# Reordering key turns and a residual add in the attention, and node scores in the graph layers, of an eight-core decoder layer

### What is the reference?

```python
# x (4, 256, 256), ctx_512 (4, 256, 64)
def attn(x):                      # 16 heads of 16, rotary positions, causal
    q, k, v = rope(q), rope(k), v     # of x @ w_qkv.T + b_qkv
    attn = softmax(where(causal, -inf, q @ k.T * 0.25))
    return (attn @ v) @ w_out.T + b_out

def gat_layer(x, adj, W, a_self, a_neigh, b):   # 8 heads of 32, twice
    feat = einsum('nf,hfo->hno', x, W)
    e = leaky_relu(attn_self[:, :, None] + attn_neigh[:, None, :], 0.2)
    alpha = softmax(e + MASK_VAL * (1.0 - adj), axis=-1)
    return elu(einsum('hnm,hmo->hno', alpha, feat) + b)

x = layernorm(x + attn(x))
x = layernorm(x + gat_layer(gat_layer(ctx_512, x, ...), x, ...))   # x is the adjacency
x = layernorm(x + ffn(x))         # 16 experts of 176, top 4, and a shared one of 704
```

### Which lines change?

In the attention, steps 5 and 6 change places, so that the lower keys of tile 1 are turned before its upper queries; step 7 (the upper keys) is turned behind scores 3 on TensorE, and copied by ScalarE between the first two groups of exponentials. The mask of scores 2 no longer stands behind ScalarE's copies, and scores 2 wait for one copy fewer. GpSimd's addition of the output bias to the residual moves from ahead of its causal masks to behind the second of them. In the graph layers, the second layer's bias and node scores of tile 0 are issued ahead of the last turn of the first layer's weights, its features ahead of its self scores, and the fillers behind them go. VectorE copies the turned weights of the second own unit ahead of the first own reciprocals.

```diff
-        turns = (0, 1, 2, 3, 4, 5, 6, 7)
+        turns = (0, 1, 2, 3, 4, 6, 5, 7)
@@ gpsimd
-            pool.wait_ge(S["bias_loaded"], 16)
-            pool.wait_ge(S["xres_loaded"], 16)
-            for t in range(NT):
-                ins = pool.tensor_tensor(xres[:, t, :], xres[:, t, :], brow[:, 1, :], ALU.add)
-            ins.then_inc(S["xres_ready"], 1)
-
-
             for i in range(6):
                 pool.wait_ge(S["exp_done"], i + 1)
                 blocks = p0[:, 8 * i:8 * i + 8, :] if i < 2 else p1[:, 4 * (i - 2):4 * (i - 1), P:T]
                 pool.affine_select(blocks, blocks, [[0, 8 if i < 2 else 4], [1, P]], ALU.is_ge, 0.0, base=0,
                                    channel_multiplier=-1).then_inc(S["masked"], 1)
+                if i == 1:
+                    pool.wait_ge(S["bias_loaded"], 16)
+                    pool.wait_ge(S["xres_loaded"], 16)
+                    for t in range(NT):
+                        ins = pool.tensor_tensor(xres[:, t, :], xres[:, t, :], brow[:, 1, :], ALU.add)
+                    ins.then_inc(S["xres_ready"], 1)
@@ scalar
             high_part(1, k3, D, 1, "k3_hi")
-            for n in range(3, 8):
+            for n in (3, 4, 6, 5):
                 turned_parts(n)
             turned_maxima(0)
             numerators(0)
+            turned_parts(7)
             numerators(1)
@@ tensor
             scores(1)
-            turn_parts(5)
             pe.wait_ge(S["klo_dve"], 1)
             turn_parts(6)
-            turn_parts(7)
+            turn_parts(5)
             pe.wait_ge(S["smax_done"], 1)
+            mask_scores(2)
+            pe.wait_ge(S["qT_act"], 4)
+            scores(2)
             pe.wait_ge(S["qT_act"], 5)
-            mask_scores(2)
-            scores(2)
             turn_maxima(0)
             pe.wait_ge(S["sel_ready"], 1)
             scoresT(0)
             pe.wait_ge(S["smax_done"], 2)
             mask_scores(3)
             scores(3)
+            turn_parts(7)
             pe.wait_ge(S["exp_done"], 1)
             scoresT(1)
@@ tensor
             turn_weights(6)
             weigh_features(5, 0, 5)
+            bias_of_second(0)
+            second_nodes(0)
             turn_weights(7)
-            second_nodes(0)
             spread_sums(1)
             weigh_features(7, 0, 5)
+            second_features(0)
             second_self(0)
-            bias_of_second(0)
-            second_features(0)
-            keep_warm(WARM_TURN, 3)
             second_nodes(1)
             second_self(1)
             keep_warm(WARM_SPLIT, 5)
@@ vector
             turned_weights(UNITS)
+            turned_weights(UNITS + 1)
             own_reciprocals(0)
-            turned_weights(UNITS + 1)
             turned_weights(UNITS + 2)
             own_reciprocals(1)
```

### What does the profiler show before the change?

The page is one execution under the profiler, slowest core; times in us unless marked ns, Lnnn a source line. Parts: engine busy times, 40 slices in busy tenths (PEclk is TensorE's granted clock), DMA queues, the critical chain, the costliest instruction groups (busy, mean ns, idle before and its releaser), DMA issues.

```text
span 113.7 us, 2082 instructions; the slowest of 8 cores (112.4 to 113.7 us)
## 1 busy us (share of the span) xinstructions
PE 105.4 (93%) x775; PEld 76.1 (67%) x775; DVE 75.6 (66%) x205; ACT 64.6 (57%) x156; POOL 15.5 (14%) x29
## 2 busy tenths in 40 slices
PE   7999999889999999798999999999999999999950
PEld 2343686667776668465665476566999999999820
DVE  2203999665943798999568776389997597752221
ACT  3311464546775999996639952189765367016210
POOL 7000297033331202000000000120000000000000
PEclk9999999999999999999999999999999999999998
DMA  2999559999999999980000000000000000000001
GB/s 58 246 218 275 183 109 287 270 275 286 337 330 324 426 320 282 301 303 0 6 0 0 0 0 0 0 0 3 0 6 0 0 0 0 6 0 0 0 0 46
DMA packets 4095, 13.92 MB, mean 122 GB/s; under 512 B 821, under 2 KB 2229, under 8 KB 3958
## 3 DMA queue, kind: packets, MB, share of 16 engines
q1 hardware_dynamic: 3798, 13.27, 39.4%
q10 hardware_dynamic: 288, 0.52, 1.3%
HBM read 13.66 MB, written 0.13 MB: 121 GB/s over the span
## 4 chain that ended last, share of the span: by engine, by line
PE 60%; DVE 22%; ACT 13%; issue 2%; POOL 0%; DVEq 0%; ACTq 0%
PE PS L966 13%; PE PS L982 11%; PE PS L558 7%; ACT work L401 6%; PE PS L975 3%; ACT work L392 3%; PE PS L567 2%; PE PS L717 2%; DVE work L1020 2%; PE PS L672 2%; DVE negm L1052 2%; PE PS L707 2%; PE PS L627 2%; PE PS L680 1%; DVE work L1131 1%
## 5 line engine op out<-in xcount | busy, mean ns | idle before, releaser
L966 PE MATMUL PS<-w,spare 128*128 128x352 f32 x96 | 18.4, 338 | 0.2 <-DVE w L1088 0.2
L966 PEld LDWEIGHTS PS<-w,spare 128*128 128x128 f32 x96 | 15.7, 189 | 0.9 <-issue 0.4
L558 PE MATMUL PS<-const-bfloat16-1.0 128*128 128x512 bf16 x47 | 15.4, 454 | 0.8 <-PEq L1426 0.8
L982 PE MATMUL PS<-probs,work 128*128 128x256 f32 (+1 forms) x56 | 13.3, 381 | 0.0
L401 ACT ACTIVATE work<-work,gmin 128x256 f32<-128x256 f32 x24 | 12.0, 514 | 0.2
L982 PEld LDWEIGHTS PS<-probs,work 128*128 128x128 f32 (+1 forms) x56 | 10.2, 190 | 1.4 <-issue 0.3
L392 ACT ACTIVATE work<-PS,self 128x256 f32<-128x256 f32 x24 | 9.2, 495 | 3.2 <-PE PS L634 3.2
L1318 DVE SCALAR_TENSOR_TENSOR qk<-gy,comb,PS 128x176 f32<-128x176 f32 x20 | 7.0, 393 | 5.9 <-PE PS L966 5.9
L1131 DVE CUSTOM_DVE_ANT_0 work<-work,mk 128x256 f32<-128x256 f32 x24 | 9.0, 420 | 1.4 <-ACT work L392 1.4
L558 PEld LDWEIGHTS PS<-const-bfloat16-1.0 128*128 128x128 bf16 x47 | 5.1, 113 | 6.7 <-issue 4.7
L717 PE MATMUL PS<-con,work 128*128 128x128 f32 x48 | 7.8, 285 | 1.5 <-ACT work L401 1.3
(11 more groups left out here) (198 smaller groups left out, 191.8 us busy)
## 6 DMA issues: line engine op xcount, KB each, us to landing
probs<-in_wdown SPq DMA_DIRECT2D x1, 3584.0 KB, 14.9
wg_sb<-in_wgate SPq DMA_DIRECT2D x2, 1760.0 KB, 15.7
wu_sb<-in_wup SPq DMA_DIRECT2D x2, 1760.0 KB, 20.6
wqkv_sb<-in_wqkv ACTq DMA_DIRECT2D x2, 256.0 KB, 3.9
gw<-in_gatw SPq DMA_DIRECT2D x1, 371.0 KB, 6.8
xT_sb<-in_xT SPq DMA_DIRECT2D x2, 128.0 KB, 3.7
wqkv_sb<-in_wqkv SPq DMA_DIRECT2D x1, 256.0 KB, 6.4
x<-in_bvo SPq DMA_DIRECT2D x1, 256.0 KB, 6.7
```

Of the source, the lines that this page charges most:

```text
L558: pe.matmul(PS[:, bank, 0:cols], warm[:, 0:P], warm[:, 0:cols], start=True, stop=True, skip_group_check=True)
L966: mm = pe.matmul(PS[:, bank + c % 2, 0:CH], a, b, start=(n == 0), stop=(n == len(terms) - 1))
L982: mm = pe.matmul(PS[:, 4, 0:D], hidT[0:n, i, :], wd_sb[0:n, i, :], start=False, stop=(i == NHT - 1), skip_group_check=True)
```

### What were the times without the change?

| | |
|---|---|
| median of 3 runs | 115.36 us (115.14 to 115.6) |
| the profiled execution's own time | 115.45 us |
| its span on the slowest core | 113.7 us (cores 112.4 to 113.7) |
| TensorE matmul busy | 105.4 us (93%) |
| VectorE busy | 75.6 us (66%) |
| ScalarE busy | 64.6 us (57%) |
| GpSimd busy | 15.5 us (14%) |
| chain that ended last | PE 60%, DVE 22%, ACT 13%, issue 2% |
| granted TensorE clock, mean of each die | 0.998 and 0.995 of full speed |

### What did the forecast say?

The prediction took a chain of waits through TensorE, VectorE and ScalarE until 79 us as the bound. Attention 0.5 plus graph layers 1.1 minus 0.1 for the swapped copy gave 1.5 us, from 115.36 to 113.8 us, range 113.2 to 114.7.

### What happened to the run time?

Run time went down by 1.3%.

| | before | changed |
|---|---|---|
| median of 5 runs each | 115.17 us (115.1 to 115.6) | 113.74 us (113.64 to 113.92) |
| ratio, 95% interval | | 0.9873 (0.9853 to 0.9893) |
| span of the profiled execution, slowest core | 113.7 us | 112.0 us (cores 111.1 to 112.0) |
| TensorE matmul busy | 105.4 us | 103.9 us |
| granted clock, median core of each die | 0.998, 0.995 | 0.997, 0.999 |

The changed kernel is 1.3% faster by the ratio, which of 115.17 us is 1.46 us. Some executions of any of these kernels show a lower granted clock on one die and take longer; the ratios leave them out, while the medians further down count them. The chain behind the change is the same as before, only earlier: the second group of matmuls of the feed-forward's third chunk (`PE PS L966`), the first of the feed-forward that is on the chain, began at 79.40 us before and begins at 77.89 us now.

What follows compares the result with a forecast made beforehand.

Steps and rivals of the forecast that it cites:

- Everything until 79 us is on the chain, so a lead arrives: Whole kernel to 79 us: waits pass between TensorE, VectorE and ScalarE without DMA slack, so earlier work should reach the end.
- VectorE's low part of the upper keys (the subtraction that gives it) ends about 0.4 us sooner: Attention: with GpSimd's residual add moved, this VectorE step, 0.88 us beside it, should end about 0.4 us sooner.
- The mask of the third scores ahead of the wait for the copies brings 0.35 us more: Attention: the third scores' mask runs during ScalarE's copy of the lower keys instead of behind it, giving 0.35 us.
- The upper keys are turned in TensorE's wait for the exponentials, at no cost: Attention: TensorE turns the upper keys while it waits for the exponentials; no time was counted for it.
- The add's new place costs 0.25 us: Attention, near 27 us: GpSimd's add beside VectorE's node scores and maxima takes 0.25 us off the gain, an estimate.
- The node scores of tile 0 fit mostly in TensorE's 0.54 us wait: Graph layers, last turn: most of their 0.58 us fits in the wait for an exponential, winning 0.4 us before the weighing.
- Behind the ELU the second node scores wait only for TensorE: Graph layers, behind the weighing: with node scores, bias and fillers away, they follow tile 1's ELU, giving 0.7 us.
- VectorE's swapped copy costs under 0.1 us: Graph layers: the swapped order of VectorE's copy was estimated to cost under 0.1 us, and 0.1 us was subtracted.
- The way to lose that was named: Turns or feed-forward's start: TensorE at 1.2 GHz for some 3 us, giving about 116.5 us; chance of slower 0.04.

### Why the sum of the prediction was right, though terms of it were off

The measured outcome is 1.46 us or 1.3% faster (ratio 0.9873, 0.9853 to 0.9893; 115.17 to 113.74 us, where 113.8 us was forecast). It has two causes that add up. In the attention, VectorE's subtraction for the upper keys of tile 1 no longer runs beside GpSimd's residual add (0.88 us became 0.41 us), and the third scores wait for fewer copies: 0.66 us by positions in the traces. In the graph layers, 0.74 us of TensorE's work (bias 0.31 us, two fillers 0.43 us) no longer stands between the weighing and the second node scores: 0.78 us with what was won ahead of the weighing. Made alone, the attention's part ran at a ratio of 0.9957 (0.9933 to 0.9981), the graph layers' part at 0.9935 (0.9916 to 0.9955).

- **Everything until 79 us is on the chain, so a lead arrives.** This held. The 0.70 us by which the second exponentials came early at 24.73 us stood unchanged at 50 us, and the 1.5 us behind the graph layers are still 1.51 us at the feed-forward's third chunk (79.40 to 77.89 us).
- **VectorE's low part of the upper keys (the subtraction that gives it) ends about 0.4 us sooner once GpSimd's residual add is away.** It held: 0.88 us became 0.41 us. The changed kernel with nothing but the add put back had 0.88 us again, and lay 0.47 us behind the changed one at the second exponentials. This is the largest single piece of the attention's gain. The 0.48 us that the forecast took as the undisturbed length, from the same subtraction for the queries, is slightly long. The Trainium skill, SBUF — State Buffer, section "Who interferes with whom", says that a VectorE instruction with two SBUF inputs contends with a GpSimd instruction that reads SBUF; this subtraction has two SBUF inputs, and the trace agrees with 0.88 against 0.41 us. Another pair of that kind does not agree, as the last section shows.
- **The mask of the third scores ahead of the wait for the copies brings 0.35 us more.** About right: the first exponentials came 0.85 us sooner, 0.81 us without the cores' shift, where 0.75 us were summed. The two edits need each other. The add moved alone gained 0.31 us, as ScalarE still copied the upper queries ahead of the lower keys; the order alone, read at the second exponentials with the add put back, gained 0.19 us; together they gave 0.66 us.
- **The upper keys are turned in TensorE's wait for the exponentials, at no cost.** This step failed by a small size. The turn holds TensorE until 23.58 us, and the exponentials are done at 23.37 us; the lead fell from 0.85 to 0.70 us.
- **The add's new place costs 0.25 us, by collision with VectorE's node scores and maxima.** This step failed: it cost nothing. The add ran at 26.88 to 28.29 us beside both, and they took 0.46 and 1.21 us, as before. The estimate carried the loss of one instruction to others that read differently: the subtraction has both tensor inputs in SBUF, the maxima read PSUM alone, and the node scores one tensor of each. By the same section of the Trainium skill, a VectorE instruction with at most one SBUF input, outside the modes that use two ports, does not contend with GpSimd; the trace agrees, with 1.21 us for the maxima beside the add and 1.21 us without.
- **The node scores of tile 0 fit mostly in TensorE's 0.54 us wait ahead of the last turn of the weights, and 0.4 us are won before the weighing.** This step failed: 0.09 us were won, in the whole change and in the graph layers' part alone. The wait also had to take the bias, which was moved there with them: 0.31 + 0.58 us of work against 0.54 us, so the last turn lost 0.28 us of its lead. That loss was not hidden, for the weighing needs ScalarE's copy of the turned weights (0.60 us) as well as its place in TensorE's list. Before, the copy ended at 53.62 us and TensorE came to the weighing only at 54.14 us; now the copy ends last, at 53.21 us, and the weighing starts 0.14 us behind it. So 54.14 - 53.62 - 0.14 = 0.38 us could be won there, and 0.28 us of it went with the later turn. With the node scores alone put behind the turn again, the bias left 0.23 us of the wait, the turn started 0.28 us sooner, the weighing only 0.09 us later and the second node scores 0.10 us later. The bias behind the weighing, with the node scores ahead of the turn, was not tried.
- **Behind the ELU the second node scores wait only for TensorE, and clearing its list gives 0.7 us.** It held: 0.78 - 0.09 = 0.69 us, limited as forecast by the ELU. This is the largest cause of the second gain. With the two fillers alone put back the second node scores started 0.20 us later; the rest of their 0.43 us fell in the wait for the ELU that is there now. That the bias (0.31 us) and the node scores brought the rest is read from the chain and was not tried. The order of features and self scores was not tried alone either; both stand ahead of the second node scores in either order.
- **VectorE's swapped copy costs under 0.1 us.** No cost is seen: the lead is 1.48 us at the second node scores, 1.49 us at the weighing of the second layer and 1.51 us at the feed-forward. The swap was not tried alone.
- **The way to lose that was named, TensorE granted the 1.2 GHz level without the fillers,** did not come: the clock of 50 to 65 us is at 1.00, the 2.4 GHz level, with the fillers and without, and TensorE was busy 14.1 of these 15 us without them. The 116.5 us that were given for it do not follow from their own terms: 3 us of work doubled would give 113.8 + 3.0 = 116.8 us, and 3 us spent at that level 113.8 + 1.5 = 115.3 us, which is no loss.

That the total came out at 1.5 us was in part luck, as errors of like size were opposite: 0.16 us too little in the attention (0.5 for 0.66 us), 0.32 us too much in the graph layers (1.1 for 0.78 us), and 0.1 us set aside for a swap that cost nothing. The intervals of the single parts are 0.4 to 0.8 us wide, so the steps of 0.1 to 0.5 us rest on positions in one trace each, not on times.

### What carries over to other kernels?

Where a piece of work is moved out of a stretch, follow every input of the instruction that joins behind it: the piece may have hidden the slack of one input, and its new place may delay another (0.58 us of work moved, 0.1 us won). Count everything that moves into a wait against its length (0.89 us into 0.54 us). Look at the operands when asking whether VectorE loses time to GpSimd: the instructions that lost had both inputs in SBUF, and those reading PSUM lost nothing beside the same add, so a GpSimd piece with slack belongs beside the latter. Two edits on one wait, here a shorter producer and a better order of the copies, can be worth more together (0.66 us) than the sum of each alone (0.50 us).

### What did the runs show of the hardware?

The loss beside GpSimd is not in proportion to VectorE's work. In the kernel before, a subtraction of 128x8 elements that takes 0.17 us undisturbed took 0.55 us, and ended with GpSimd's mask (29.90 + 0.63 = 30.53 us). The timelines of the kernel before, VectorE and then GpSimd:

```profile
25.46 0.17 DVE L1061 TENSOR_TENSOR w<-negm,w 128x8 fp32r<-128x8 f32 x1
...
30.01 0.55 DVE L1061 TENSOR_TENSOR w<-negm,w 128x8 fp32r<-128x8 f32 x1
...
29.90 0.63 POOL L326 TENSOR_SCALAR_AFFINE_SELECT probs<-probs 128x512 f32<-128x512 f32 x1 [2.28 <-ACT probs L378]
```

It looks like a wait inside the instruction's busy time, and not like a slower rate, so the profile counts it as busy and no list of waits shows it. The Trainium skill, SBUF — State Buffer, section "Who interferes with whom", calls it an exclusive lock that the later one waits out; this row agrees, and it is on the chain in both kernels, at 0.56 us.

A larger loss of the same kind stands untouched on the chain of both kernels. The two additions that rotate tile 1 (both inputs in SBUF) start at 13.80 us beside GpSimd's own subtractions and take until 15.25 us, 1.45 us in all; the same two for tile 0, with no GpSimd instruction beside them, took from 11.81 to 12.57 us, 0.76 us:

```profile
13.37 1.60 POOL L307 TENSOR_TENSOR qk<-work,qk 128x256 fp32r<-128x256 f32 x2 [10.42 <-ACT qk L351]
...
14.30 0.95 DVE L1026 TENSOR_TENSOR work<-work 128x256 f32<-128x256 f32 x1
```

Not every pair loses. In the changed kernel with the node scores of tile 0 behind the last turn again, VectorE's subtraction for the queries, with both inputs in SBUF, ran inside a GpSimd instruction that spreads eight columns of constants, also read from SBUF, over 1024:

```profile
14.22 2.96 POOL L312 TENSOR_SCALAR w<-con 128x1024 fp32r<-128x1024 f32 x1
...
15.66 0.42 DVE L1036 TENSOR_TENSOR qk<-work,qk 128x256 fp32r<-128x256 f32 x1
```

It took 0.42 us, as with nothing beside it, and was done 1.1 us before GpSimd's instruction; in the kernel before and in the changed one it took 0.48 us. So that rule of the Trainium skill, by which the subtraction would contend with it, does not hold for every GpSimd instruction that reads SBUF; what sets this one apart no run here shows.
